# Loop heads placed at a fetch block, bank waits merged by pairs, and weight row sums moved between stages of a graph kernel

### What is the reference?

```python
h = relu(layernorm(x))                                   # layer 0
agg = einsum('bij,bjf->bif', adj, h) / maximum(deg, EPS)
x = x + relu(concat([h, agg]) @ W.T)

h = relu(layernorm(x))                                   # layer 1: two hypergraph convolutions
H = (adj != 0); w = adj[:, 0, :]
Dn = 1 / einsum('nce,ne->nc', H, w)                      # weight row sums
Be = 1 / H.sum(axis=1)                                   # column counts
conv(x, W, b) = Dn * (H @ (Be * (H.T @ (x @ W.T)))) + b
x = x + conv(layernorm(relu(conv(h, W1, b1))) * gamma + beta, W2, b2)
```

### What was edited?

The hardware loops of TensorE and VectorE get a head at slot 0 of a fetch block; those of the other engines are left. TensorE's waits for banks are joined: one wait on the larger count for the two banks of a Z or W1 tile, and one for two consecutive tiles in A, C1, C3 and C4. Some waits are dropped: the first tile of A waits for the draining of Z tiles 4 to 7 only, at its steps 0, 5, 6 and 7, and the transposes no longer wait for their bank. Of the eight row sums of a graph, six stood between the tiles of C1 and two behind C1; now three stand in Z, one between A and C1, and four before the `split_u` of C2 tiles 0, 1 and 2. The reciprocals of the sums (`invert_d`) come after `split_u` 2 rather than before `split_u` 0. In graph 0 the first three sums stand between A and C1, behind `split_w0`.

```diff
-C1_SUMS = 6
+Z_WAITS = {0: 4, 5: 5, 6: 6, 7: 7}
+Z_SUMS = (2, 4, 6)
+C2_SUMS = (2, 1, 1, 0)
...
+            def take_banks(b, *uses):
+                pe.wait_ge(acc_drained, b * PER + max(bank_free(*use) for use in uses))
...
             def step_z(b, i):
-                take_bank(b, "Zx", i)
+                take_banks(b, ("Zx", i), ("Z", i))
...
-                take_bank(b, "Z", i)
...
             def transpose_t(b, j):
-                pe.wait_ge(tp_drained, hn_group(b, j) + 1)
...
                 for i in range(NT):
-                    take_bank(b, "A", i)
+                    if i % 2 == 0:
+                        take_banks(b, ("A", i), ("A", i + 1))
...
-                        if i == 0:
-                            pe.wait_ge(acc_drained, drained(b, "Z", k))
+                        if i == 0 and k in Z_WAITS:
+                            pe.wait_ge(acc_drained, drained(b, "Z", Z_WAITS[k]))
...
-            with pe.Fori(1, B - 1) as b:
+            with nc.Fori(1, B - 1, engines=(mybir.EngineType.PE,), head_slot={mybir.EngineType.PE: 0}) as b:
...
                     if i in Z_MASKS:
                         mask_rows(b, len(C4_MASKS) + Z_MASKS.index(i))
+                    if i in Z_SUMS and not first:
+                        sum_d(b, Z_SUMS.index(i))
...
                 split_h(b, NT - 1)
+                if first:
+                    split_w0()
+                    dve.wait_ge(w0_ready, 2)
+                    for i in range(len(Z_SUMS)):
+                        sum_d(b, i)
+                sum_d(b, len(Z_SUMS))
                 for e in range(NT):
                     invert_count(b, e)
                     if e >= 1:
                         make_g_lo(b, "C1", e - 1)
-                    if e < C1_SUMS:
-                        if first and e == 0:
-                            split_w0()
-                            dve.wait_ge(w0_ready, 2)
-                        sum_d(b, e)
                 make_g_lo(b, "C1", NT - 1)
-                for i in range(C1_SUMS, NT):
-                    sum_d(b, i)
-                invert_d(b)
                 if first:
                     split_w1()
+                done = len(Z_SUMS) + 1
                 for n in range(C2_LAST):
+                    for i in range(done, done + C2_SUMS[n]):
+                        sum_d(b, i)
+                    done += C2_SUMS[n]
                     split_u(b, n)
+                invert_d(b)
...
-            with dve.Fori(1, B - 1) as b:
+            with nc.Fori(1, B - 1, engines=(mybir.EngineType.DVE,), head_slot={mybir.EngineType.DVE: 0}) as b:
```

More of the change, by code:

```diff
@@ L286, in drained, with bank_free @@
             return (b + 1) * PER + (NUM[key, i] + 1)
-        def bank_free(b, key, i):
+        def bank_free(key, i):
             place, back = PLACE[key, i] - ACC_BANKS, 0
@@ L294, in bank_free @@
                 if place in AT:
-                    return (b + 1 - back) * PER + (NUM[AT[place]] + 1)
+                    return (1 - back) * PER + (NUM[AT[place]] + 1)
                 place -= ACC_BANKS
@@ L389, in _ @@
         def _(pe):
+            def take_banks(b, *uses):
+                pe.wait_ge(acc_drained, b * PER + max(bank_free(*use) for use in uses))
             def take_bank(b, key, i):
-                pe.wait_ge(acc_drained, bank_free(b, key, i))
+                take_banks(b, (key, i))
             def transpose_c0(q):
@@ L446, in step_z_plain @@
             def step_z_plain(i):
-                take_bank(0, "Zx", i)
-                take_bank(0, "Z", i)
+                take_banks(0, ("Zx", i), ("Z", i))
                 if i % 2 == 0:
@@ L492, in step_w1 @@
                     pe.wait_ge(w1_ready, 2)
-                take_bank(b, "W1x", i)
+                take_banks(b, ("W1x", i), ("W1", i))
                 for f in range(FT):
@@ L497, in step_w1 @@
                 last.then_inc(acc_full, 1)
-                take_bank(b, "W1", i)
                 for h in range(2):
@@ L544, in graph @@
                 for e in range(FIRST, NT):
-                    take_bank(b, "C1", e)
+                    if e % 2 == FIRST % 2:
+                        take_banks(b, ("C1", e), ("C1", min(e + 1, NT - 1)))
                     for k in range(NT):
@@ L584, in graph @@
                 for e in range(4, NT):
-                    take_bank(b, "C3", e)
+                    if e % 2 == 0:
+                        take_banks(b, ("C3", e), ("C3", e + 1))
                     for k in range(NT):
@@ L590, in graph @@
                 for i in range(3, NT):
-                    take_bank(b, "C4", i)
+                    if i % 2:
+                        take_banks(b, ("C4", i), ("C4", min(i + 1, NT - 1)))
                     for k in range(NT):
```

### Where does the old version spend its time?

The page is one execution under the profiler, slowest core; times in us unless marked ns, Lnnn a source line. Parts: engine busy times, 40 slices in busy tenths (PEclk is TensorE's granted clock), DMA queues, the critical chain, the costliest instruction groups (busy, mean ns, idle before and its releaser), DMA issues.

```text
span 1084.9 us, 19029 instructions
## 1 busy us (share of the span) xinstructions
PE 1049.7 (97%) x6160; PEld 923.4 (85%) x6160; DVE 734.2 (68%) x1620; ACT 359.0 (33%) x800; POOL 358.0 (33%) x690
## 2 busy tenths in 40 slices
PE   7989999999899998999999999899999999999999
PEld 3878998889788897888988889787897878989788
DVE  5788477874578746777468774577745787567762
ACT  2244322443224432254322542234422344222231
POOL 3622406234062340623307233081330813217030
PEclk9999999999899999999999999999999999999999
DMA  9531035310454103530035300363003630131001
GB/s 342 214 131 40 1 118 188 129 34 2 119 180 136 35 1 119 192 136 22 1 119 213 136 1 24 97 221 129 1 23 98 224 126 1 35 114 48 1 1 40
DMA packets 41782, 102.79 MB, mean 95 GB/s; under 512 B 5200, under 2 KB 21840, under 8 KB 40784
## 3 DMA queue, kind: packets, MB, share of 16 engines
q1 hardware_dynamic: 41680, 101.43, 27.2%
HBM read 93.00 MB, written 8.42 MB: 93 GB/s over the span
## 4 chain that ended last, share of the span: by engine, by line
PE 88%; DVE 7%; issue 3%; POOL 1%; DMA 0%; DVEq 0%; SPq 0%
PE acc L537 20%; PE acc L412 14%; PE acc L413 14%; PE acc L519 10%; PE acc L501 5%; PE acc L469 5%; PE acc L481 5%; DVE t_sb L863 5%; PE acc L483 5%; PE acc L463 3%; PE acc L495 3%; PE tp L510 3%; DVE g_sb L894 1%; PE acc L453 1%; DVE cnt L888 0%
## 5 line engine op out<-in xcount | busy, mean ns | idle before, releaser
L412 PE MATMUL acc<-tiles_sb,H 128*128 128x256 f32 (+1 forms) x1024 | 249.8, 286 | 1.5 <-DVE g_sb L894 1.5
L413 PE MATMUL acc<-tiles_sb,H 128*128 128x256 f32 x1024 | 245.2, 281 | 0.0
L537 PE MATMUL acc<-plain_sb,adjT_in 128*128 128x257 f32 x1024 | 223.2, 379 | 0.0
L537 PEld LDWEIGHTS acc<-plain_sb,adjT_in 128*128 128x128 f32 x1024 | 193.2, 189 | 29.2 <-issue 0.2
L412 PEld LDWEIGHTS acc<-tiles_sb,H 128*128 128x128 f32 x1024 | 193.2, 189 | 3.3 <-DVE g_sb L894 1.7
L413 PEld LDWEIGHTS acc<-tiles_sb,H 128*128 128x128 f32 x1024 | 193.5, 189 | 0.4
L752 POOL TENSOR_TENSOR neg_mean<-zero,x_mv 128x1 f32<-128x1 f32 x64 | 20.6, 322 | 340.5 <-DVE x_mv L1022 340.5
L519 PE MATMUL acc<-w_sb,hnT 128*128 128x256 f32 x512 | 119.8, 379 | 0.0
L412 PE MATMUL acc<-g_sb,HT 128*128 128x256 f32 x512 | 116.7, 276 | 0.0
L413 PE MATMUL acc<-g_sb,HT 128*128 128x256 f32 x512 | 116.6, 276 | 0.0
L481 PE MATMUL acc<-HT,g_sb 128*128 128x512 f32 x256 | 105.1, 411 | 10.9 <-DVE g_sb L894 10.9
(11 more groups left out here) (103 smaller groups left out, 1689.9 us busy)
## 6 DMA issues: line engine op xcount, KB each, us to landing
adj_in<-in_adj SPq DMA_DIRECT2D x64, 512.0 KB, 5.2
adjT_in<-in_adj_t SPq DMA_DIRECT2D x64, 512.0 KB, 3.5
x_sb<-in_x SPq DMA_DIRECT2D x32, 256.0 KB, 6.5
out<-s_sb SPq DMA_DIRECT2D x64, 128.0 KB, 2.9
cT_raw<-in_x_t SPq DMA_DIRECT2D x7, 1024.0 KB, 5.7
wrow<-in_adj SPq DMA_DIRECT2D x8, 512.0 KB, 4.8
mean_row<-means SPq DMA_DIRECT2D x7, 512.0 KB, 3.6
w_raw<-in_w SPq DMA_DIRECT2D x3, 512.0 KB, 10.0
```

The lines of the kernel that those rows point to most:

```text
L412: nc.tensor.matmul(acc(key, t)[:, 0:wide], lhs, hi, start=(k == 0), stop=False)
L413: last = nc.tensor.matmul(acc(key, t)[:, 0:F], lhs, lo, start=False, stop=(k == NT - 1))
L537: last = nc.tensor.matmul(acc("A", i)[:, 0:F + 1], adjT_in[:, i % SLOTS, k, :], zb1[:, k, :], start=(k == 0), stop=(k == NT - 1))
```

### What were the times without the change?

| what | value |
|---|---|
| median of 3 runs (lowest, highest) | 1086.1 us (1082.81, 1086.62) |
| profiled execution: time, span | 1086.89 us, 1084.9 us |
| TensorE matmul busy | 1049.7 us, 97% of the span |
| VectorE busy | 734.2 us, 68% |
| ScalarE, GpSimd busy | 359.0 us, 358.0 us (33% each) |
| chain that ended last | TensorE 88%, VectorE 7%, issue 3%, GpSimd 1% |
| granted TensorE clock, mean | 0.991 of full speed |

### What happened to the run time?

Run time went down by 2.5%.

The changed kernel took 1056.64 us (median of 4, 1056.28 to 1056.85) against 1084.45 us for the kernel before on the same chip: ratio 0.9747, interval 0.9716 to 0.9777.

What follows compares the result with a forecast made beforehand. The prediction took TensorE to bound the kernel, busy 1049.7 of 1084.9 us; 14 (sums) + 3 (heads) + 1 (waits) - 5 (Z) = 13 us gained, giving 1072 us, range 1063 to 1081.

Steps and rivals of the forecast that it cites:

- The aligned heads: At the five loop gaps, 2.7 us each, an aligned head probably takes off a part: 3 us gained in all.
- VectorE's head: At the loop's return, VectorE's own head waits for TensorE and is worth nothing.
- The sums out of C1: Without sums in C1, TensorE's C2 waits for the low parts of g go: about 2 us a graph, 14 us.
- 5 us lost in Z: Three sums exceed VectorE's idle time in Z, delaying Z tile 7 for A: 0.8 us a graph, 5 us lost.
- Graph 0: In graph 0 the sums and the weight split stand ahead of C1; counted as nothing either way.
- Fewer waits: Fewer waits on TensorE bring a gain of about 1 us.
- The way to the other side: VectorE's Z delay stalls TensorE in A and C1, 3 us a graph; head adds fetching: about 1093 us; slower 0.03.

### Why the forecast went the right way and missed the size

**The main cause.** The forecast was a gain of 13 us; 27.8 were measured. Most of it is the loop's return, where TensorE goes from a graph's last stage, C4, to the next graph's first, Z. The step that failed is the term for the aligned loop heads: put at 3 us, they measured 18.5. With the two loop heads alone, the kernel before went from 1083.7 to 1065.1 us; with the row sums moved as well and the waits as before it took 1052.9, 12.2 us more; the joined waits then took 3.7 us back, to the 1056.6 of the whole change. In the kernel before, TensorE loaded its loop's code again in every turn (64 instruction packets, 19 after the change, and one packet under way in each gap); it stood still at the five returns, and Z behind four of the gaps then ran partly at half clock. The other terms missed too, and by luck nearly cancelled: the gain was put 5 us too low in Z, 3 too low for the sums, 5 too high in graph 0 and 5 too high for the waits. The forecast time of 1072 us took the 13 us off the traced span of 1084.9 and not off the median of 1086.1, which is 1 us.

**The aligned heads, forecast as 3 us.** This term was the largest error. The forecast counted only the 13.7 us that the list of waits books as issue, and assumed without a reason that most of each gap would remain. All of it went. And the gap had a second price that no list of waits shows: after 3.1 us of standing still TensorE ran the next 2.9 us at a granted clock of 0.50, so Z took 12.77 us where it takes 11.14 at full clock. From C4 to A the five returns took 150.6 us before and 128.4 after, 22.2 us in the traces, where the kernel before was caught in one of its longer executions; 14.5 of them are the gaps and 7.7 the slow Z stages. The fetching itself could have been read ahead of the change from the instruction queues: 64 packets, 41 of them between 284 and 923 us, inside the loop.

The Trainium skill, "Runtime: NRT & Kernel Launch", section "Instruction fetch mechanics", says that a taken branch to code outside the loaded window "forces a DMA fetch of the target page before execution can continue"; the kernel before agrees, with gaps of 2.5 to 3.3 us and packets of 16 KB (1.05 MB in 64). The Trainium skill says in the same section that "there's no instruction cache that benefits from spatial locality"; here the measurement decides otherwise, as the changed loop went through its returns with no instruction packet between 284 and 923 us. "TensorE: Matmul & The Clock Gate", section "What's actually happening", has the Trainium skill's rule that recent activity sets TensorE's clock; the granted 0.50 behind four of the five gaps agrees.

**VectorE's head, forecast as worth nothing because VectorE waits there for TensorE.** True in the kernel before, where TensorE's own gap covered VectorE's: behind the gap above, TensorE's first Z tile was complete near 422.5 us and VectorE began to drain it at 422.73. With TensorE's gap gone it no longer holds: the changed kernel without VectorE's head took 1066.7 us, 10 us more, as VectorE began to drain the first Z tile 2.5 us late (418.31 against about 415.8) and TensorE ran out of banks.

**The sums out of C1, forecast as 14 us.** The mechanism was right. C2's first three tiles went from about 13.3 to 11.0 us in each of the seven later graphs, 17.3 us in all, 1.5 of them because one graph had also lost clock there (14.84 us). Graph 0 took part of it back: with the two heads placed and the waits as before, moving the sums took the kernel from 1065.1 to 1052.9 us, 12.2 in all.

**5 us lost in Z, forecast because the last Z tile would be drained too late for A.** None was lost: A takes 27.54 us before and after. The delay came (the changed kernel's last Z tile is drained at 425.9, 2.1 us after A began at 423.81), but the deadline was misread. Each step of A is two matmul records, so the eighth step comes after 14 records of 0.215 us, 3.0 us after A's start, and not after 1.6. The timelines of the changed kernel, VectorE and TensorE:

```profile
425.14 0.75 DVE L1003 SCALAR_TENSOR_TENSOR plain_sb<-acc,z_main,cross_sb 128x512 f32<-128x512 f32 x1
```

```profile
423.81 4.50 PE L540 MATMUL acc<-plain_sb,adjT_in 128*128 128x257 f32 x20
```

The twenty records run without a break. The page had it: A's line counts 1024 matmuls for 8 graphs of 64 steps.

**Graph 0, forecast as nothing either way.** It lost 5.1 us: three more sums stand ahead of its first low part of g, so TensorE waits 7.7 us in C1 and then runs part of the stage at half clock (mean granted 0.80 over C1). C1 and C2's first three tiles of graph 0 took 31.7 us in the kernel before and 36.8 in the changed one. With the sums as before, but all else of the change, they took 31.7 again; with the waits as before 33.8, so 3 of the 5 us need the joined waits too.

**Fewer waits, forecast as a gain of 1 us.** By themselves they cost 3.7 us (1052.9 us with the old waits, 1056.6 with the joined ones), because joining waits makes the first tile of a pair wait for the second tile's bank. Only without a placed head do they help, and then much: 1073.5 us with all of TensorE's code as before, 1056.5 with the joined waits and no head.

**The way to the other side** that was named, VectorE never making up its delay in Z and TensorE stalling in A and C1, did not come in A, where VectorE was busy for only 21.3 of 27.54 us in the kernel before; in C1 the later graphs lost about 0.25 us each, by the joined wait. Nor did the aligned head add code to fetch: the packets fell from 64 to 19.

**What stays open.** Joining the waits shortens the loop's code and shifts where it begins, and the sum for each wait's count was written another way with it. Which of these kept TensorE's code loaded without a head was not tried, nor was a head at another slot. The kernel before loaded 45 packets of 16 KB more over its five returns, nine a turn; why a placed head or the joined waits make them needless is not shown.

### What carries over to other kernels?

Where an engine stands still at a loop's return for no wait that the profile shows, look at the packets of the instruction queues: if they go on through the loop, the code is loaded again in every turn. Here placing the loops' heads won back the whole gap and, on TensorE, the half-clock stretch behind it, and for TensorE the joined waits did so as well. Look at every engine near the critical path, since one engine's gap hides another's. Join two waits only where the later of the two conditions has always long been met: in a late stretch the first tile pays for the second's.

### What was not expected of the hardware?

TensorE's loop body runs through all its returns without any instruction packet once its head is placed, with the longer as with the shorter code (19 packets in both), and the shorter code does so without a placed head as well (19). The price of a gap also varied by the clock: two gaps of nearly the same length in the kernel before (C4 with its gap 17.07 and 17.10 us, 14.54 of them C4) were followed by a Z of 12.80 us, partly at a granted clock of 0.50, and by one of 11.26 us at 1.00. The time of the kernel before scatters with the clock: nine runs of it went from 1080.07 us at a mean granted clock of 0.998 to 1089.13 us at 0.987, where four with the two heads alone lay between 1063.47 and 1065.57 us.
